# Other orders of work in a vision block's attention and experts: the last image's body, two slots per image, the experts' weights

## The edit

In attention's bodies, pair 11 of the scores of the next image comes ahead of head 10 instead of behind it, and VectorE normalizes the image after the next earlier within its heads. In the last body (`ending`), image 14 goes through its statistics, normalization, transposes, logits and picks; the epilogue keeps its ranks, places and scatter, and there GpSimd scatters image 13 ahead of the last two additions. In the experts' stage the weight of a block is made one step ahead of its use, behind the sum of the block before, in one of four columns, and ScalarE scales a block one step later.

```diff
@@ -517,6 +517,8 @@
...
 POST_SCALE = 8
+
+ENDING_STATS, ENDING_SCALE, ENDING_NORM, ENDING_TURN, ENDING_LOGITS, ENDING_PICKS = 5, 6, 7, 9, 10, 11
@@ -550,7 +552,8 @@
...
-PAIRS_BEFORE = {4: 3, 8: 8, 10: 11}
+PAIRS_FIRST = {10: 11}
+PAIRS_BEFORE = {4: 3, 8: 8}
@@ -746,6 +749,10 @@
...
+        def ending(i):
+
+            return isinstance(i, int) and i == IMAGES - 1
+
@@ -965,9 +972,9 @@
...
             def epilogue():
+                scatter(IMAGES - 3, 1)
...
                 residual_add(IMAGES - 1, 1, 2)
-                scatter(IMAGES - 3, 1)
@@ -1083,8 +1090,10 @@
...
                         maximum_rows(i + 1, 0)
-                    if post and h == POST_SCALE:
+                    if post and h == (ENDING_SCALE if ending(i) else POST_SCALE):
                         post_scale(i - 1)
+                    if ending(i) and h == ENDING_TURN:
+                        post_transposed(i - 1)
@@ -1098,10 +1107,9 @@
...
                 products(IMAGES - 1, GROUPS - 1)
-                post_transposed(IMAGES - 2)
-                post_scale(IMAGES - 1)
...
                 post_ranks(IMAGES - 2)
+                post_scale(IMAGES - 1)
@@ -1349,18 +1357,23 @@
...
                         maximum(i, p, LAST_PAIRS[1])
+                    if front and h in PAIRS_FIRST:
+                        maximum(i + 1, 1 - p, PAIRS_FIRST[h])
...
                         layernorm_refine(i + 2, 2 * (h - 4))
-                    if post and h in (9, 10):
+                    if post and h in (9, 10) and not ending(i):
...
                         layernorm_stats(i + 2, p, STATS_SLOT[h])
-                    if post and h == 8:
+                    if post and h == 8 and not ending(i):
...
                         sums_inverse(i, 0)
+                    if prep and h in NORM_SLOT:
+                        for t in NORM_SLOT[h]:
+                            layernorm(i + 2, p, t)
@@ -1377,16 +1390,24 @@
...
                         picks_step(i - 2, n)
-                    if post and h in POST_STATS_SLOT:
+                    if ending(i) and h == ENDING_STATS:
+                        post_stats(i - 1, 1 - p)
+                        post_moments(i - 1)
+                    if ending(i) and h == ENDING_NORM:
+                        for part in range(4):
+                            post_refine(i - 1, part)
+                        post_norm(i - 1, 1 - p)
+                    if ending(i) and h == ENDING_PICKS:
+                        for n in range(PICKED):
+                            picks_step(i - 1, n)
+                        sum_inverse(i - 1)
+                    if post and h in POST_STATS_SLOT and not ending(i):
                         post_stats(i - 1, 1 - p, POST_STATS_SLOT[h])
-                    if prep and h in NORM_SLOT:
-                        for t in NORM_SLOT[h]:
-                            layernorm(i + 2, p, t)
...
                         picks_step(i - 2, n)
-                    if post and h in (9, 10):
+                    if post and h in (9, 10) and not ending(i):
                         post_refine(i - 1, 2 * (h - 9) + 1)
-                    if post and h in POST_NORM_SLOT:
+                    if post and h in POST_NORM_SLOT and not ending(i):
@@ -1399,9 +1420,6 @@
...
                     post_refine(IMAGES - 1, part)
-                for n in range(PICKED):
-                    picks_step(IMAGES - 2, n)
-                sum_inverse(IMAGES - 2)
@@ -1586,6 +1604,8 @@
...
                         query(i + 1, 1 - p, COUPLE_SLOT[h])
+                    if front and h in PAIRS_FIRST:
+                        scores_by_query(i + 1, 1 - p, PAIRS_FIRST[h])
@@ -1638,23 +1658,30 @@
...
                         latents(i + 2, ps_m[:, 1, :])
+                    if ending(i) and h == ENDING_TURN:
+                        pe.wait_ge(scaled_ready, GROUPS * i + 1)
+                        post_turn(i - 1, 1 - p)
+                    if ending(i) and h == ENDING_LOGITS:
+                        pe.wait_ge(ctx_ready, GROUPS * i + 2)
+                        pe.wait_ge(ranks_ready, i - 1)
+                        post_logits(i - 1)
...
                         pe.wait_ge(scaled_ready, GROUPS * i + 1)
+                        if ending(i):
+                            pe.wait_ge(x2T_ready, i)
...
             def epilogue():
+                pe.wait_ge(route, PICKED * (IMAGES - 2) + LOGITS_READ)
...
                 turn_products(IMAGES - 1, 2)
-                for i in range(IMAGES - 2, IMAGES):
-
-                    pe.wait_ge(scaled_ready, GROUPS * IMAGES)
-                    pe.wait_ge(x2T_ready, i)
-                    post_turn(i, i % 2)
-                    pe.wait_ge(ctx_ready, GROUPS * IMAGES)
-                    pe.wait_ge(ranks_ready, i)
-                    post_logits(i)
-                    post_ranks(i)
+                post_ranks(IMAGES - 2)
+                pe.wait_ge(scaled_ready, GROUPS * IMAGES)
+                post_turn(IMAGES - 1, 1)
+                pe.wait_ge(ranks_ready, IMAGES - 1)
+                post_logits(IMAGES - 1)
+                post_ranks(IMAGES - 1)
@@ -1725,7 +1752,7 @@
...
         ratio = sb("ratio", [128, 2])
-        weight = sb("weightB", [128, 2])
+        weight = sb("weightB", [128, DRAIN])
@@ -1916,7 +1943,7 @@
...
                     act.wait_ge(added, 16 * (j - u % DRAIN - AHEAD + DRAIN + 1))
-                act.activation(result[:, u, :], summed[:, u % 2, :], ACT.Copy, scale=weight[:, u % 2:u % 2 + 1]).then_inc(result_ready, 1)
+                act.activation(result[:, u, :], summed[:, u % 2, :], ACT.Copy, scale=weight[:, u % DRAIN:u % DRAIN + 1]).then_inc(result_ready, 1)
@@ -1927,11 +1954,13 @@
...
                 x_half(j + 1, u + 1)
-                scale(j - 1, (u - 1) % AHEAD)
+                if not isinstance(j, int) or j >= 2:
+                    scale(j - 2, (u - 2) % AHEAD)
...
                 silu(j, u)
+                scale(j - 2, u - 2)
@@ -2043,6 +2072,9 @@
...
                 dve.tensor_copy(of_now[:, :], past[:, bass.ds(j, 1), :].rearrange("p j e -> p (j e)")).then_inc(now_ready, 1)
+                if not isinstance(j, int) or j > 0:
+                    dve.wait_ge(weight_ready, j)
+                    dve.nop(nofuse=True)
@@ -2053,11 +2085,12 @@
...
                 dve.reciprocal(ratio[:, 0:1], ratio[:, 0:1]).then_inc(inverted, 1)
-                if used(j):
-                    dve.wait_ge(result_ready, j - 1)
+                if not isinstance(j, int) or j >= DRAIN:
+                    dve.wait_ge(result_ready, j - DRAIN + 1)
+                    dve.nop(nofuse=True)
...
                 dve.nop(nofuse=True)
-                dve.tensor_tensor(weight[:, u % 2:u % 2 + 1], ratio[:, 1:2], ratio[:, 0:1], ALU.mult).then_inc(weight_ready, 1)
+                dve.tensor_tensor(weight[:, u % DRAIN:u % DRAIN + 1], ratio[:, 1:2], ratio[:, 0:1], ALU.mult).then_inc(weight_ready, 1)
@@ -2065,20 +2098,20 @@
...
                 balance()
+                for j in range(2):
+                    weigh(j, j)
...
                 h_half(j - 1, u - 1)
+                x_half(j + 1, u + 1)
+                finish(j - 1, (u - 1) % AHEAD)
                 goal(j + 1, (u + 1) % AHEAD)
-                x_half(j + 1, u + 1)
-                weigh(j - 1, (u - 1) % AHEAD)
-                finish(j - 1, (u - 1) % AHEAD)
+                weigh(j + 1, (u + 1) % AHEAD)
...
                 h_half(j - 1, u - 1)
-                weigh(j - 1, u - 1)
...
                 h_half(j, u)
-                weigh(j, u)
```

## The computation

```python
h = tokens(x) @ W + b                    # 5 shifted copies, 16x16 patches, normalized
h = concatenate([h, txt], axis=1)        # (16, 324, 192)
# attention on layernorm(h)
latent = einsum('bnh,rh->bnr', ln, basis_w)                     # rank 64
scores = einsum('bnr,hrs,bms->bhnm', latent, head_mats, latent) / 8
h = h + softmax(scores) @ v                                     # 12 heads of 16
# experts on layernorm(h), flat over 5184 tokens
probs = softmax(flat @ router_w.T); topk_probs, topk_idx = top_k(probs, 2)
importance = probs.sum(axis=0)
running = 1 + 0.1 * (importance - 1) + 0.01
balanced = topk_probs / running[topk_idx]; balanced /= balanced.sum(-1)
outs = silu(flat @ w1[e].T) @ w2[e].T                           # 192 -> 512 -> 192
h = h + (outs of the two picked experts * balanced).sum(1)
```

## The kernel as it stood

| what | value |
| --- | --- |
| time, median of 3 | 1283.29 us |
| profiled execution: its time, its span | 1285.91 us, 1284.1 us |
| TensorE (PE) busy | 1014.2 us, 79% |
| VectorE (DVE) busy | 809.9 us, 63% |
| ScalarE (ACT) busy | 598.1 us, 47% |
| GpSimd (POOL) busy | 372.0 us, 29% |
| PE busy from 740 to 780 us, attention's images | 37.94 of 40 us, granted clock 1.00 |
| PE busy from 840 to 860 us, between the stages | 0 of 20 us, granted clock 0.50 |
| PE busy from 980 to 1240 us, experts | 217.73 of 260 us, granted clock 1.00 |
| whole run, PE at L1471 (scores by query), idle ahead of it for row_max of L1183 | 20.8 us |
| whole run, PE at L2157 (second layer), idle ahead of it for hT_lo of L2017 | 58.1 us |
| row maximum L1183 | 811 ns, 248 of them |
| sum of halves L2024 / result L1919 | 0.56 us / 456 ns, 88 of each |

### Its profile

How to read it: one execution, slowest core, us unless ns; L and a number is a source line. 1 busy time by engine, 2 the same in 40 slices (tenths; PEclk the granted TensorE clock), 3 DMA queues, 4 the chain that set the end, 5 groups by cost and what they waited for, 6 DMA issues and landing times. The chain is left out here.

```text
span 1284.1 us, 27506 instructions
## 1 busy us (share of the span) xinstructions
PE 1014.2 (79%) x7372; PEld 842.2 (66%) x7373; DVE 809.9 (63%) x2600; ACT 598.1 (47%) x1249; POOL 372.0 (29%) x561
## 2 busy tenths in 40 slices
PE   1659883588999999999999999517888888888882
PEld 1558783466777777777777777415766766666671
DVE  3569997455766777677676766328555555565551
ACT  0057881144555555556555555315444444444441
POOL 2112211000033323233233333551333333333331
PEclk9878996689999999999999999757999999999996
DMA  8460002335444434444344443124233333333324
GB/s 190 82 171 19 22 19 65 78 82 166 99 108 113 110 95 108 110 114 110 98 112 107 109 109 80 33 72 127 42 52 49 47 48 50 48 46 50 47 37 137
DMA packets 107900, 107.92 MB, mean 84 GB/s; under 512 B 17280, under 2 KB 100628, under 8 KB 107760
## 3 DMA queue, kind: packets, MB, share of 16 engines
q1 hardware_dynamic: 87932, 85.31, 26.6%
q0 software_dynamic: 17664, 17.83, 9.1%
q10 hardware_dynamic: 2228, 3.93, 1.2%
HBM read 41.93 MB, written 28.90 MB: 55 GB/s over the span
## 5 line engine op out<-in xcount | busy, mean ns | idle before, releaser
L1183 DVE TENSOR_REDUCE row_max<-ps_s 128x2 f32<-128x648 f32 x248 | 201.1, 811 | 118.8 <-PE ps_s L1471 116.5
L1030 ACT ACTIVATE probs<-ps_t 108x512 f32<-108x512 f32 (+1 forms) x384 | 200.8, 574 | 48.2 <-PE ps_t L1497 41.6
L1861 POOL DMA_INDIRECT sum<-result,goal_int x88 | 137.0, 1556 | 257.5 <-DVE goal_int L2013 165.0
L1496 PE MATMUL ps_t<-q_lo,lat_one 128*108 128x324 f32 (+2 forms) x768 | 197.9, 295 | 3.3 <-DMA q_lo<-max_rows 1.9
L1497 PE MATMUL ps_t<-q_hi,lat_t 128*108 128x324 f32 (+2 forms) x768 | 188.2, 287 | 0.0
L1471 PE MATMUL ps_s<-lat_q,q_hi 128*128 128x324 f32 x481 | 133.4, 357 | 36.5 <-DVE row_max L1183 20.8
L2157 PE MATMUL ps_y<-w_both,hT_hi 128*128 x352 | 116.0, 385 | 58.2 <-DVE hT_lo L2017 58.1
L1496 PEld LDWEIGHTS ps_t<-q_lo,lat_one 128*108 128x108 f32 x768 | 134.7, 175 | 7.7 <-issue 3.9
L1497 PEld LDWEIGHTS ps_t<-q_hi,lat_t 128*108 128x108 f32 x768 | 134.9, 176 | 1.4
L947 POOL TENSOR_TENSOR h_back<-h_back,scaled 128x192 f32<-128x192 f32 x48 | 28.7, 597 | 369.0 <-DVE scaled L1200 245.3
L1471 PEld LDWEIGHTS ps_s<-lat_q,q_hi 128*128 128x128 f32 x481 | 79.0, 194 | 81.9 <-DVE row_max L1183 31.4
(11 more groups left out here) (281 smaller groups left out, 2300.8 us busy)
## 6 DMA issues: line engine op xcount, KB each, us to landing
q_hi<-q_couple SPq DMA_DIRECT2D x384, 81.0 KB
lines<-in_x SPq DMA_DIRECT2D x8, 1176.0 KB
rows<-rows_by_expert SPq DMA_DIRECT2D x88, 100.5 KB, 2.0
q_lo<-q_lo SPq DMA_DIRECT2D x96, 81.0 KB
w_raw<-in_L_ffn_w SPq DMA_DIRECT2D x1, 3072.0 KB, 12.1
w_raw<-in_L_ffn_w SPq DMA_DIRECT2D x2, 1536.0 KB, 12.7
h<-tok SPq DMA_DIRECT2D x28, 84.0 KB
h_front<-h SPq DMA_DIRECT2D x16, 147.0 KB
```

The source lines that it names most:

```text
L1030: act.activation(probs[:, slot, a:b], ps_t[0:KEYS, a:b], ACT.Exp, scale=SCORE_SCALE).then_inc(probs_ready, 1)
L1183: dve.tensor_reduce(row_max[:, p, 2 * j:2 * j + chunks], src[:, :].rearrange("p (c m) -> p c m", c=2)[:, 0:chunks, 0:N], AX, ALU.max).then ...
L1496: pe.matmul(ps_t[0:KEYS, a:b], lat_one[:, p, keys], q_lo[:, p, queries], start=True, stop=False)
L1861: pool.indirect_dma_start(sum_dram[:, :], bass.IndirectOffsetOnAxis(goal_int[:, u, :], 0), result[:, u, :], None, compute_op=ALU.add).then ...
```

## Expected

Limits: TensorE in attention's images, GpSimd at that stage's end, the chain to hT_lo in the experts' loop. 1283.3 - 15 (attention) - 1.5 (its end) - nothing (experts) = 1266.8, say 1267 us, range 1251 to 1280.

## Timing with the edit

New time over old: 0.977, so faster.

| kernel | median us (range, runs) | ratio to before, 95% interval |
| --- | --- | --- |
| before, beside it | 1283.92 (1280.93 to 1289.07, 4) | 1 |
| changed | 1254.20 (1250.76 to 1257.17, 4) | 0.977 [0.9746, 0.9794] |

The changed kernel is 29.7 us faster. 1267 us had been forecast, in a range of 1251 to 1280 us. A mark is the start of one instruction, in us from the start of its run.

A forecast was written before the change was run, and what follows sets the result against it.

The forecast's parts named there:

- I count nothing for 88 blocks: Experts' loop: ScalarE's result leaves the chain, the next weight enters between sum and hT_lo; no gain counted.
- 0.05 + 0.56 + 0.1 + 1.1: Experts' loop: new chain from second layer's end to hT_lo, including sum 0.56 and next weight 1.1, 1.8 us.
- TensorE's 46.1 us of waiting for hT_lo: Experts' loop before the change: TensorE was said to wait 46.1 us in 260 us for hT_lo.
- The slow side: Experts' loop: weight lengthens each block 0.25 us, 22 us in all; attention gives back only 10; 1294 us; slower 0.06.
- 15 us of the 26 us of TensorE's two waits: Attention's bodies: row-maximum and normalized-tile waits come to 26 us over 14 images; 15 us was taken as gain.
- the 38 us of the forecast: Attention's bodies: assumed length of one image, some 38 us, used to turn TensorE's waits into waits an image.
- the 1.4 us an image: Attention's bodies: TensorE's wait for a row maximum, 12.3 us over 320 us, taken as about 1.4 us an image.
- Attention's end, 1.5 us: Stage's end, GpSimd the limit: image 13's earlier scatter fills 2.26 us idle; image 15's chain then limits, so 1.5 us.
- hidden behind the scatters: Last body: image 14 early takes 3.2 us of picks off VectorE, adds about 2.2 us to TensorE; both behind GpSimd's scatters.

## Afterwards

### Why the forecast held the time and missed where it came from

**The main cause.** Half of the 29.7 us is the experts' stage. With that stage alone put back the kernel took 1269.9 us against 1254.2. A block's length is set there by how soon hT_lo, VectorE's low part of the hidden values, starts behind the end of the second layer before it. In before this took 1.6 us in most blocks, along the sum, ScalarE's result and ScalarE's hT_hi, and 2.03 us in 39 of 88, in which the weight was late and held up the sum by 0.4 us. The change takes the weight from ahead of the sum and the result from ahead of hT_hi, and puts the next weight between sum and hT_lo: 1.50 us in most blocks, 1.57 on average, where before had 1.83 (980 to 1180 us).

Four kernels show what each move is worth, by the length of the stage: 424.4 us with result and weight in their old places, 412.2 us with the weight alone moved ahead, 375.9 us with the result alone moved late, and 408.3 us with both. The weight's move alone gives 12 us, by the long blocks that go; the common block stays at 3.93 us. The result's move alone gives 48 us. Together they give 16, since the weight behind the sum is then what hT_lo waits for: with the result late it costs 32 us, 30 of them in the blocks. (VectorE's read of the goals moves along with the weight; it is 0.06 us from start to start.) With the weight in its old place and the result late the whole kernel took 1224.4 us.

**The experts' stage, "I count nothing for 88 blocks": this step failed.** The argument was that the result leaves the chain but the next block's weight, 1.1 to 1.28 us, enters it between sum and hT_lo, so that hT_lo comes 1.8 us behind the second layer, no sooner than in the mean block of before. The place was right, and so was the mean of before, 1.83 us. What was mis-sized is the sum of terms for the new chain, 0.05 + 0.56 + 0.1 + 1.1: in the changed kernel hT_lo comes 1.50 us behind the second layer, 0.3 us less than counted. The weight takes 0.93 us from its first copy to hT_lo, 0.17 less than its 1.1, and the copy starts 0.57 us behind the second layer instead of 0.71. The 1.28 us had been read from a block in which the weight's first copy, 128x8, took 0.50 us instead of 0.16; that copy's mean from 980 to 1220 us was 297 ns in before and 163 ns in the changed kernel. The forecast also put TensorE's 46.1 us of waiting for hT_lo into 260 us; they are those of 290 us (980 to 1270), and from 980 to 1240 us they are 40.6. The mean block went from 4.15 to 3.90 us, 21.6 us over 87 of them. Of that 2.2 us went at the start, where the first hT_lo comes at 41.06 instead of 38.90 us into the stage, since two weights are now made ahead of it; and 3.4 us at the end, where the span outlasts the last hT_lo by 27.7 instead of 24.3 us. With results one step late, two of GpSimd's adding stores, each waiting for the one before, are still to start when TensorE ends, instead of one: the last starts 7.1 us behind TensorE's end, and 2.6 us in before. With the result alone moved late it is 7.3 us, with the weight alone moved ahead 3.9 us. That leaves 16.

GpSimd's last stores in the changed kernel (timeline), around TensorE's end at 1228.3 us:

```profile
1225.88 1.56 POOL L1888 DMA_INDIRECT sum<-result,goal_int  x1 [2.62 <-ACT result L1946]
1231.13 1.56 POOL L1888 DMA_INDIRECT sum<-result,goal_int  x1 [3.70 <-DMA sum<-result,goal_int]
1235.44 1.56 POOL L1888 DMA_INDIRECT sum<-result,goal_int  x1 [2.75 <-DMA sum<-result,goal_int]
```

Why the result's place weighs so much is in the blocks: with the weight ahead and the result in its old place ScalarE starts hT_hi at 1064.43, 0.63 us after TensorE turned the hidden values (1063.80), because the result waits for the sum and hT_hi for the result; in the changed kernel it starts 0.04 us behind that end (1065.61, 1065.65). The Trainium skill, Perfetto Trace Analysis, section Tensor Engine Instruction (MATMUL, LD_WEIGHTS), calls ScalarE, VectorE and GpSimd "strict FIFO"; this trace agrees, by those 0.63 us, and by VectorE's hT_lo, which in the changed kernel starts 0.42 us after its input is done (1066.25, 1066.67) because a weight needed one block later is ahead of it.

**The slow side, a weight on VectorE's chain making each block 0.25 us longer, 1294 us: did not come.** The weight does sit on that chain in every block, but a block became 0.25 us shorter.

**Attention's bodies, 15 us of the 26 us of TensorE's two waits: the mechanism held, the size was near.** With both orders put back (pair 11 behind head 10, the normalization late) the kernel took 1267.6 us, so they are worth 13.4 us (10.5 by the ratios to before); by the marks in the traces the images gave 12.7 us. An image took 35.2 us in before, and not the 38 us of the forecast. The wait for the normalized tiles is gone, as forecast. Of the row maximum's wait less could go than counted: the 1.4 us an image had all been put down to the pair behind pair 11, but the trace of before has a second such wait in every other image. That one is larger, stands ahead of the last pairs, and isn't touched. Waits of one image that has both, in before (timeline of TensorE; idle before in brackets):

```profile
477.35 0.41 PE L1471 MATMUL ps_s<-lat_q,q_hi 128*128 128x324 f32 x1 [1.57 <-DVE row_max L1183]
...
502.32 0.76 PE L1433 MATMUL ps_m<-identA,xn 98*96 98x98 f32 x6 [0.52 <-DVE xn L1157]
...
505.28 0.56 PE L1471 MATMUL ps_s<-lat_q,q_hi 128*128 128x324 f32 x2 [0.93 <-DVE row_max L1183]
```

and in the changed kernel:

```profile
476.52 0.41 PE L1489 MATMUL ps_s<-lat_q,q_hi 128*128 128x324 f32 x1 [1.74 <-DVE row_max L1191]
...
501.83 0.57 PE L1489 MATMUL ps_s<-lat_q,q_hi 128*128 128x324 f32 x2 [0.35 <-DVE row_max L1191]
```

0.93 became 0.35, 0.52 became nothing: 1.1 us, of which 0.9 us an image arrived (35.19 to 34.27 us).

**Attention's end, 1.5 us: right in kind, too small.** It gave 4.1 us, by GpSimd's distance from image 14's addition to the experts' start, 60.73 us before, 56.66 us after, and 60.71 us with the last body and the epilogue alone put back. Counted was GpSimd's 2.26 us of idle ahead of the last addition. Missed was the 3.34 us ahead of image 13's places: they need VectorE's inverse of the sums, and that stood behind a refinement which waited for ScalarE's scale. Taking image 14 early removes that wait too, which the forecast had called hidden behind the scatters.

**The sum.** 15 + 1.5 + 0 = 16.5 us was forecast; by the spans it was 10.3 + 4.1 + 16.0 = 30.4 us, where the 10.3 are the images' 12.7 less 2.4 us of a later start. The time lay inside the range, 3 us from its lower end, but not for the reasons given: the largest term of the gain had been put at zero, and the range's width covered it.

### What to carry to other kernels

When two pieces of work that nobody waits for stand ahead of an operand that the matmuls wait for, on two engines, move them one at a time and time each: here one move alone gave 48 us of the stage, the other alone 12, and both together 16. Put work that is not needed yet where its engine idles (here while VectorE waits for the second layer), not behind the event that starts the chain. And size such a term from several blocks or from the mean of its row, not from one block; a copy that takes three times its usual time is being held by something.

### What the runs showed of the hardware

In before, the 128x8 copy at the head of the weight takes 0.16 us, or in 39 of the 88 blocks 0.30 to 0.52 us. Each of the 39 starts while GpSimd's indirect DMA instruction, 1.55 us long, is under way, 0.51 to 0.73 us behind its start, and ends 1.02 to 1.04 us behind it. One of them (timeline of before):

```profile
1128.18 1.55 POOL L1861 DMA_INDIRECT sum<-result,goal_int  x1 [2.36 <-DVE goal_int L2013]
...
1128.72 0.49 DVE L2045 COPY of_now<-past 128x8 f32 x1
```

Copies that start up to 0.50 us behind such a start take 0.16 us (1124.27 and 1124.77 is one). So do those that start 0.97 us and more behind it in the kernel with the result alone moved late (one at 1023.00, 1.02 us behind 1021.98), although GpSimd's instruction is then still under way. The Trainium skill, SBUF — State Buffer, section SBUF: two separate sides, says that VectorE, when an operation takes both its pairs of ports, and GpSimd lock one shared pair exclusively and for the whole instruction, so that the one that comes second blocks. The held copies fit that only in part: they are let go 1.03 us into GpSimd's 1.55 us, and those that start earlier or later than the 39 are not held, which a lock for the whole instruction would not give. No run here took the DMA away, so this cause is argued and not shown. What is shown is that in the three kernels in which the weight or the result had moved this copy took 163, 161 and 157 ns on average, against 297 ns in before (980 to 1220 us).

A second thing was not expected: with every wait for hT_lo gone the block is 3.43 us long, but the mean stays at 3.55 us, as in each eight blocks three are longer (3.53, 3.6 and 4.2 us). In the longest TensorE stands still twice without a wait for another engine, 0.33 us ahead of the first layer and 0.34 us ahead of the second (1027.63 and 1029.85 us), once in eight blocks, which is the length of the kernel's loop; that is most of its extra 0.8 us. Why it does, and what the two others wait for, is open.
